# A decoder kernel: another bank for one transpose, a peak turned beside the scores, and a gate in two passes

### What is the reference?

```python
def _L1_attn_ref(x, w_qkv, w_out, b_out, w_th):      # 16 heads of 64, windows of 5 blocks of 16
    ...
    sim = jnp.einsum('bhnid,bhnjd->bhnij', qw, kw)
    ...
    attn = stable_softmax(sim, axis=-1)
    attn = jnp.einsum('gh,bhnij->bgnij', w_th, attn)
    out = jnp.einsum('bhnij,bhnjd->bhnid', attn, vw)
    ...
def _L1_xattn_ref(Q, K, V, w_q, b_q, w_k, b_k, w_v, b_v, w_o, b_o):   # 16 heads of 8
    ...
    scores = jnp.einsum('bhqd,bhkd->bhqk', q, k) / scale
    attn = jax.nn.softmax(scores, axis=-1)
    out = jnp.einsum('bhqk,bhkd->bhqd', attn, v)
    ...
def _L3_ffn_ref(inputs, gamma, beta, w_q, keys, key_in, key_out):     # 8 heads, 32 x 32 experts, the best 8
    ...
    all_scores = (sx[..., :, None] + sy[..., None, :]).reshape(b, n, h, k * k)
    all_idx = (ix[..., :, None] * nk + iy[..., None, :]).reshape(b, n, h, k * k)
    scores, pk = jax.lax.top_k(all_scores, k)
    ...
    o = jax.nn.gelu(o, approximate=False) * jax.nn.softmax(scores, axis=-1)
    return jnp.einsum('bnhk,bnhkd->bnd', o, w_up)
```

### What was edited?

In the mixed attention the norm is turned into T[0] in place of G, and ahead of the keys; ScalarE takes it ahead of the keys as well, and the first turn of the next step waits until it has been taken. In the narrow attention without mask or causal order, the peaks are turned into a free part of Q, so that all four score products go into B in order and only the subtractions wait for the peaks' copy; the products into Q wait for that copy instead. In the retrieval the gate of a pair becomes two instructions of 512 columns, each with its own wait for its exponential; the counts of the waits double.

```diff
--- before.py
+++ after.py
@@ -1334,6 +1334,8 @@
                     u = 2 * n + k
                     pe.wait_ge(weight_ready, u + 1)
                     wait(pe, prT_ready, u - 1)
+                    if k == 0:
+                        wait(pe, zs_ready, bounded((n + 2) // J + 2, NB))
                     for g in range(4):
                         last = nc.tensor.transpose(T[k][:, part(g)], pr[:, u % RING, g, :], consts["ident"][:, :])
                     last.then_inc(t_full, 1)
@@ -1351,31 +1353,30 @@
                         if g == 3:
                             last.then_inc(s_full, 1)
 
-            def free(qs, ks, ns):
+            def free(qs, ks):
 
                 wait(pe, q_ready, bounded(qs, END))
                 wait(pe, k_ready, bounded(ks, END))
-                wait(pe, zs_ready, bounded(ns, NB))
 
             def query(n):
                 b, j = divmod(n, J)
                 pe.wait_ge(zs_ready, b + 1)
-                free(n, n, b + 1)
+                free(n, n)
                 for c in range(4):
                     last = nc.tensor.matmul(G[:, part(c)], w["q"][:, part(4 * j + c)], zs[:, b % KEPT, :], start=True, stop=True)
                 last.then_inc(q_full, 1)
 
             def key(n):
                 b, j = divmod(n, J)
-                free(n + 1, n, b + 1)
+                free(n + 1, n)
                 for c in range(4):
                     last = nc.tensor.matmul(G[:, part(c)], w["k"][:, part(4 * j + c)], zs[:, b % KEPT, :], start=True, stop=True)
                 last.then_inc(k_full, 1)
 
             def norm(b, n):
-                free(n + 1, n + 1, b)
+                wait(pe, prT_ready, 2 * (n - 2) + 1)
                 pe.wait_ge(normal_ready, b + 1)
-                nc.tensor.transpose(G[:, 0:P], normal[:, b % KEPT, :], consts["ident"][:, :]).then_inc(norm_full, 1)
+                nc.tensor.transpose(T[0][:, 0:P], normal[:, b % KEPT, :], consts["ident"][:, :]).then_inc(norm_full, 1)
 
             def gathered(n):
                 b, j = divmod(n, J)
@@ -1411,10 +1412,10 @@
                     gathered(n - 2)
                 if inside(n - 4):
                     project(n - 4)
+                if j == J - 1 and seq(b + 2):
+                    norm(b + 2, n)
                 if inside(n + J):
                     key(n + J)
-                if j == J - 1 and seq(b + 2):
-                    norm(b + 2, n + J)
 
         @block.scalar
         def _(act):
@@ -1450,7 +1451,7 @@
                 wait(act, q_full, (b - KEPT + 1) * J)
                 wait(act, k_full, (b - KEPT + 1) * J)
                 wait(act, half_done, J * (b - KEPT + 1))
-                nc.scalar.copy(zs[:, b % KEPT, :], G[:, 0:P]).then_inc(zs_ready, 1)
+                nc.scalar.copy(zs[:, b % KEPT, :], T[0][:, 0:P]).then_inc(zs_ready, 1)
 
             for n in steps:
                 b, j = divmod(n, J)
@@ -1466,10 +1467,10 @@
                     take_projected(n + J, q_full, qT, q_ready)
                 if inside(n):
                     softened(n, 0)
+                if j == J - 1 and seq(b + 2):
+                    take_norm(b + 2)
                 if inside(n + J):
                     take_projected(n + J, k_full, kT, k_ready)
-                if j == J - 1 and seq(b + 2):
-                    take_norm(b + 2)
 
         @block.vector
         def _(dve):
@@ -1594,6 +1595,7 @@
     VRING = 6 if rms else 4
     LEAD = 3 if rms else 2
     folded = "bo" in w
+    beside = causal or keyed is not None
     with ExitStack() as ctx:
         m = Names(nc, ctx, layer)
         stats, mv = m.sb("stats", [P, 2, 6]), m.sb("mv", [P, 2, 2])
@@ -1623,6 +1625,7 @@
         S = m.ps("S", (P, 2, 512))
         B = m.ps("B", (P, SIDE, 512))
         Q, G = m.ps("Q"), m.ps("G")
+        turned_peak = B[:, 0, 0:P] if beside else Q[:, 2 * P:3 * P]
         names = ("consts_ready shift_full shift_ready zeroed eps_ready mv_ready rstd_ready normal_ready phase_full "
                  "sq_ready proj_full q_ready k_ready v_ready expanded s_full mx_ready split_ready peak_full peak_ready "
                  "st_full exp_ready o_full rz_ready on_ready y_ready added term_ready sum_ready qk_ready ms_ready "
@@ -1717,8 +1720,13 @@
 
             def turn_peak(b):
                 pe.wait_ge(split_ready, 2 * b + 2)
-                wait(pe, exp_ready, b * SIDE)
-                nc.tensor.transpose(B[:, 0, part(0)], peak[:, b % 2, :, :].rearrange("p r c -> p (r c)"),
+                if beside:
+                    wait(pe, exp_ready, b * SIDE)
+                else:
+                    wait(pe, on_ready, b - 1)
+                    if b == 0 and folded:
+                        pe.wait_ge(shift_ready, 1)
+                nc.tensor.transpose(turned_peak, peak[:, b % 2, :, :].rearrange("p r c -> p (r c)"),
                                     consts["ident"][:, :]).then_inc(peak_full, 1)
 
             def project(b):
@@ -1736,7 +1744,9 @@
                 nc.tensor.matmul(G[:, part(2)], kv, w["v"], start=True, stop=True).then_inc(proj_full, 1)
 
             def back(b):
-                order = list(range(1, SIDE)) + [0]
+                order = list(range(1, SIDE)) + [0] if beside else range(SIDE)
+                if not beside:
+                    wait(pe, exp_ready, b * SIDE)
                 if causal:
                     for r in order:
                         if r == 0:
@@ -1752,11 +1762,10 @@
                         nc.tensor.matmul(B[:, r, :], keyed["ident"], keyed["high"][:, some], start=True, stop=False)
                         nc.tensor.matmul(B[:, r, :], keyed["ident"], keyed["low"][:, some], start=False, stop=False)
                 for r in order:
-                    if r == 0:
-                        pe.wait_ge(peak_ready, b + 1)
                     nc.tensor.matmul(B[:, r, :], kT[rows(r), b % 3, :],
                                      qT[rows(r), b % 3, 4 * (r % 2):4 * (r % 2) + 4, :],
                                      start=not (causal or keyed), stop=False)
+                pe.wait_ge(peak_ready, b + 1)
                 for j in range(SIDE):
                     for r in range(SIDE):
                         last = nc.tensor.matmul(B[:, r, part(j)], minus[rows(r), part(j)],
@@ -1786,8 +1795,10 @@
                 pe.wait_ge(exp_ready, (b + 1) * SIDE)
                 pe.wait_ge(v_ready, b + 1)
                 wait(pe, on_ready, b)
-                if b == 0 and folded:
+                if beside and b == 0 and folded:
                     pe.wait_ge(shift_ready, 1)
+                if not beside:
+                    wait(pe, peak_ready, min(b + 2, NB))
                 for j in range(SIDE):
                     for r in range(SIDE):
                         nc.tensor.matmul(Q[rows(r), part(0)], v1[:, b % VRING, r, 32 * j:32 * j + 32],
@@ -1888,7 +1899,7 @@
                     b = t - 1
                     act.wait_ge(peak_full, b + 1)
                     wait(act, st_full, b - 1)
-                    nc.scalar.copy(peakT[:, b % 2, :], B[:, 0, part(0)]).then_inc(peak_ready, 1)
+                    nc.scalar.copy(peakT[:, b % 2, :], turned_peak).then_inc(peak_ready, 1)
                     exponential(b)
                 if rms and has(t + 1):
                     projected(t + 1)
@@ -3407,7 +3418,7 @@
             def grids(b, p):
                 if p == 0:
                     pe.wait_ge(level_ready, b + 1)
-                wait(pe, gated_ready, PAIR * b + p)
+                wait(pe, gated_ready, 2 * (PAIR * b + p))
                 for i in range(2):
                     rows = slice(64 * i, 64 * i + 64)
                     last = nc.tensor.matmul(B[:, i, :], levelT[rows, b % 2, p % 4, :], pickb[rows, half(p)],
@@ -3415,7 +3426,7 @@
                 last.then_inc(grid_full, 1)
 
             def turn(b, p):
-                pe.wait_ge(gated_ready, PAIR * b + p + 1)
+                pe.wait_ge(gated_ready, 2 * (PAIR * b + p + 1))
                 if p % 4 == 0:
                     wait(pe, hw_ready, 2 * (b - 1) + p // 4 + 1)
                 for i in range(2):
@@ -3489,7 +3500,7 @@
                         act.wait_ge(logit_full, PAIR * b + p + 1)
                         if p == 0:
                             act.wait_ge(offset_ready, b + 1)
-                        wait(act, gated_ready, PAIR * b + p - 1)
+                        wait(act, gated_ready, 2 * (PAIR * b + p - 1))
                         for i in range(2):
                             h = p % 4 * 2 + i
                             nc.scalar.activation(expd[:, p % 2, i, :], A[:, i, :], ACT.Exp,
@@ -3561,10 +3572,11 @@
                 for p in range(PAIR):
                     if has(b):
                         dve.wait_ge(grid_full, PAIR * b + p + 1)
-                        dve.wait_ge(exp_ready, 16 * b + 2 * p + 2)
                         wait(dve, w_full, PAIR * b + p - 1)
-                        v.scalar_tensor_tensor(gated[:, p % 2, :, :], B[:, :, :], K + 0.5, expd[:, p % 2, :, :],
```

(5 more changed lines are left out.)

### What did one profiled run look like?

The page is one execution under the profiler, slowest core; times in us unless marked ns, Lnnn a source line. Parts: engine busy times, 40 slices in busy tenths (PEclk is TensorE's granted clock), DMA queues, the critical chain, the costliest instruction groups (busy, mean ns, idle before and its releaser), DMA issues. The chain is left out here.

```text
span 3128.5 us, 60986 instructions
## 1 busy us (share of the span) xinstructions
PE 2713.6 (87%) x22428; PEld 1940.2 (62%) x22444; DVE 2060.5 (66%) x5008; ACT 1197.2 (38%) x2402; POOL 1156.1 (37%) x1401
## 2 busy tenths in 40 slices
PE   7589597989998979999999798798897597888888
PEld 6467365547776746666787576534797375455555
DVE  3288564237774656565677696398867555599995
ACT  3233132415553432221566365201600133566664
POOL 1186652104443400000455454176502533345552
PEclk9899698989999989999999799799998688899999
DMA  1100000000002033333100100020096000000000
GB/s 62 40 2 2 29 2 2 0 5 1 1 1 85 2 77 99 97 100 95 40 2 2 66 8 4 14 49 0 15 263 159 37 2 2 1 1 1 1 2 14
DMA packets 47906, 108.49 MB, mean 35 GB/s; under 512 B 5632, under 2 KB 10256, under 8 KB 46096
## 3 DMA queue, kind: packets, MB, share of 16 engines
q1 hardware_dynamic: 47632, 104.80, 11.5%
HBM read 99.00 MB, written 5.78 MB: 33 GB/s over the span
## 5 line engine op out<-in xcount | busy, mean ns | idle before, releaser
L3377 POOL TENSOR_TENSOR L3f_spots<-L3f_spots,L3f_value 128x256 bf16<-128x256 bf16 x256 | 168.6, 693 | 169.1 <-DVE L3f_spots L3548 169.1
L3495 ACT ACTIVATE L3f_expd<-L3f_A,L3f_offset 128x512 f32<-128x512 f32 x256 | 162.2, 684 | 91.1 <-PE L3f_A L3403 89.1
L3566 DVE SCALAR_TENSOR_TENSOR L3f_gated<-L3f_B,L3f_expd 128x1024 f32<-128x1024 f32 x128 | 156.5, 1223 | 45.7 <-ACT L3f_expd L3495 38.8
L2435 DVE TENSOR_TENSOR L1f_h<-L1f_gate,L1f_up_ps 128x512 f32<-128x512 f32 x132 | 90.8, 688 | 134.6 <-ACT L1f_gate L2340 115.5
L2308 PEld LDWEIGHTS L1f_y<-weights,L1f_h 128*128 128x128 f32 x1056 | 137.9, 193 | 63.0 <-issue 56.3
L2340 ACT ACTIVATE L1f_gate<-L1f_gate_ps 128x512 f32<-128x512 f32 x132 | 78.9, 598 | 242.0 <-PE L1f_gate_ps L2294 241.8
L3423 PE MATMUL L3f_W<-ident,L3f_gated 128*128 128x128 f32 x1024 | 141.9, 282 | 0.9 <-DVE L3f_gated L3566 0.9
L2308 PE MATMUL L1f_y<-weights,L1f_h 128*128 128x128 f32 x1056 | 138.7, 276 | 4.1 <-DVE L1f_h L2446 4.1
L2294 PE MATMUL L1f_gate_ps<-zT,weights 128*128 128x512 f32 x264 | 137.1, 602 | 0.0
L2296 PE MATMUL L1f_up_ps<-zT,weights 128*128 128x512 f32 x264 | 136.4, 599 | 0.0
L2935 PE MATMUL L2f_values_up<-weights,L2f_values_src 128*128 128x512 f32 x256 | 126.2, 619 | 9.4 <-DVE L2f_values_weighed L2950 9.4
(11 more groups left out here) (667 smaller groups left out, 7265.7 us busy)
## 6 DMA issues: line engine op xcount, KB each, us to landing
L1f_share<-shares SPq DMA_DIRECT2D x128, 256.0 KB, 3.5
L2f_out_share<-head_shares SPq DMA_DIRECT2D x128, 256.0 KB, 7.0
weights<-in_w_L_ffn SPq DMA_DIRECT2D x1, 6432.0 KB, 18.0
weights<-in_w_L_ffn SPq DMA_DIRECT2D x1, 4644.0 KB, 14.4
head_shares<-L2f_values_turnedw SPq DMA_DIRECT2D x16, 256.0 KB, 5.1
weights<-in_w_L_ffn SPq DMA_DIRECT2D x1, 2837.0 KB, 10.4
weights<-in_w_L_attn SPq DMA_DIRECT2D x1, 2180.5 KB, 7.9
weights<-in_w_L_attn SPq DMA_DIRECT2D x1, 2112.0 KB, 8.1
```

Of the source, the lines that this page charges most:

```text
L2435: v.tensor_tensor(h[:, n % RING, :], gate[:, n % SRING, :], Up[n % 2][:, :], ALU.mult).then_inc(product_ready, 1)
L3377: nc.gpsimd.tensor_tensor(spots[:, g, :, :], spots[:, g, :, :], value[:, g, :].unsqueeze(1).to_broadcast([P, nk, K]), ALU.mult).then_inc(s ...
L3495: nc.scalar.activation(expd[:, p % 2, i, :], A[:, i, :], ACT.Exp, bias=offset[:, b % 2, h:h + 1]).then_inc(exp_ready, 1)
L3566: v.scalar_tensor_tensor(gated[:, p % 2, :, :], B[:, :, :], K + 0.5, expd[:, p % 2, :, :], ALU.is_gt, ALU.mult).then_inc(gated_ready, 1)
```

### What were the times without the change?

| What | Before |
|---|---|
| Time, median of 3 (lowest to highest) | 3126.98 us (3120.69 to 3127.68) |
| The profiled execution: its time, its span | 3130.36 us, 3128.5 us |
| TensorE / VectorE / ScalarE / GpSimd busy | 2713.6 / 2060.5 / 1197.2 / 1156.1 us |
| Gates of the retrieval (line 3566) | 128, 1223 ns each |
| Exponentials of the retrieval (line 3495) | 256, 684 ns each |
| VectorE idle before the gates, until ScalarE's exponential | 38.8 us, 39 times |
| TensorE's weight loads of the levels waiting for the gates | 89.6 us, 108 times |

### What was expected?

The prediction took the kernel as a row of stages that do not overlap, each costed by itself. Gains of 11, 15 and 7 us sum to 33 us, less something for waits that move: 3096 us, between 3082 and 3113.

### Did it help?

Change in run time: -1.5%.

The kernel takes 3077.05 us (median of 4 runs, 3075.76 to 3082.84) where the kernel before took 3126.03 us (4 runs beside it): a ratio of 0.9849, 95% interval 0.9835 to 0.9863, or 49.0 us less. In the traces all four stages that were changed gave more than was forecast.

A forecast was written before the change was run, and what follows sets the result against it.

The forecast's parts named there:

- The narrow attention, forecast 15 us: Layers 1 and 3: side 0's score product no longer waits for the peaks' copy; about 0.5 us a batch, 32 batches.
- The mixed attention, forecast 11 us: First attention of layer 1: TensorE's 0.72 us idle before the norm goes; about 0.7 us a batch, 16 batches.
- The retrieval, forecast 7 us: VectorE's split gates: about 0.8 us won and 0.4 us lost a batch, and a little at the end.
- The cost of a second pass: Retrieval gates on VectorE: two passes of 512 columns cost about 0.06 us more than one of 1,024.
- the earlier starts: Retrieval gates: the first pass starts 0.64 us earlier where exponentials are awaited; about 0.8 us won a batch.
- The path to a slower kernel, near 3140 us: Retrieval: each second pass costs VectorE its full 0.15 us over 128 pairs, earlier starts only move waits; slower given 0.04.

### Why was the prediction right in direction and too small?

The kernel became 49.0 us faster for three reasons. In the mixed attention TensorE no longer stops before the norm; in the narrow attention a score product no longer stands between the copy of the peaks and the work behind it; in the retrieval VectorE starts each gate on the first of its two exponentials. With the mixed attention changed alone the kernel gained 15.7 us, with the narrow attention alone 23.7 us, with the gate alone 10.4 us. The forecast was 3096 us, from gains of 11, 15 and 7 us; measured were 3077.05 us, below its range of 3082 to 3113 us. The places and the causes that it named were right. The step that failed is the sizing: all three gains were put too low, that of the narrow attention most.

**The narrow attention, forecast 15 us, measured 23.7 us: the largest miss.** The forecast took 0.5 us a batch, from where the product of side 0 starts behind the copy of the peaks (2547.16) to 2547.69, where it let the subtraction of side 0 begin. But the product is two records, and at 2547.69 only the second starts, for another 0.59 us. The 16 subtractions came in pieces around it, with 0.23 and 0.24 us between loads, and the stretch from the copy to the next scores lasted 1.44 us. With the product moved ahead they run in one piece and it lasts 0.60 us. That is 0.84 us a batch and not 0.5, and a full batch shrank by just that, from 8.01 to 7.17 us. With the peaks in the other bank but that product left behind the copy, nothing was won and 6.2 us were lost, so the order is the cause. The forecast also missed a small cost: at the end of a stage the peaks wait for VectorE's division in their new bank. In the full change the last batch takes 6.66 us where it took 5.53 us, which is part of why two stages of 16 batches gave less than 32 times 0.84 us.

**The mixed attention, forecast 11 us, measured 15.7 us.** The forecast counted the 0.72 us in which TensorE stood still before the norm, once a batch. The stretch from the keys to the next scores lost 0.93 us. The rest is the way in and out of the stop: the products of the keys (801.61 to 802.67) now overlap the next turn (from 802.51) by 0.16 us, and the norm adds 0.11 us to the row of products where it took 0.13 us before the turn followed. One of the stops, before the third norm, was 2.28 us long and went too. From the first norm to the last the trace lost 15.5 us (236.3 to 220.8 us).

**The retrieval, forecast 7 us, measured 10.4 us.** The cost of a second pass was sized well: 0.07 us for the 0.06 us forecast. The gain was mis-sized. The forecast put about 0.8 us a batch on the earlier starts, where the kernel before showed waits of 1.16 us before the gate of pair 0 and 0.38 us before that of pair 3. Between two kernels in which the subtraction told of next stood elsewhere, the split took 1.19 us a batch off these two waits. In the kernel before, that subtraction of VectorE ran beside one of GpSimd for 1.05 us in place of 0.21 us, and hid how long pair 3 had to wait for TensorE and ScalarE. The earlier gates moved it out of GpSimd's way, so VectorE was ready to use the first exponential. Moving that subtraction alone, with the gate whole, changed nothing (3125.00 us against 3125.13 us): the gate of pair 3 then waited 1.29 us. Splitting the gate on top of it won 12.5 us. So the split is the cause, and the end of the stall a condition that came along with it. That the split would have won less had the stall stayed follows from the timeline; it was not run.

The path to a slower kernel, near 3140 us, did not come about: a second pass cost 0.07 us and not 0.15 us, and the earlier starts did end waits. Nor does that path add up by the forecast's own terms: 128 passes at 0.15 us are 19 us, less than the 26 us that it gave to the two attentions.

### What carries over to other kernels?

When one product of a group waits for a copy, count the whole stretch from the copy to the next independent work, and every record of that product: here the stretch lost 0.84 us where the first record alone suggested 0.5 us. When a stop of an engine goes, look at the instructions on both sides of it as well: here 0.72 us of idle time were worth 0.93 us. A stall on a nearly full engine can still be free: before taking it out alone, find the next chain that ends at the same instruction, and shorten that one.

### What did the runs show of the hardware?

A subtraction of 128 x 64 on VectorE with both inputs in SBUF took 0.21 to 0.23 us when GpSimd was idle or started later (0.25 us later in the kernel with the gate alone), and 1.05 us when a GpSimd instruction of 1.16 us had started 0.19 us before it; it ended 0.08 us after that one. The Trainium skill, page "SBUF — State Buffer", section "SBUF: two separate sides", states that a VectorE instruction with two SBUF inputs and a GpSimd instruction that reads SBUF take one shared port pair for their whole length, and whoever starts second waits. This trace agrees (2854.61 and 2854.69 us for the two ends). The gates read one input from PSUM and kept their 1.21 to 1.23 us in all 128 cases of the kernel before, whatever GpSimd did.
